# A four-layer transformer block on eight cores: the last gate two chunks ahead, and filler products in two more places

## The chip, the cores and the metric

The kernel runs on the 8 cores of one Trainium2 chip, as one program on each core; the cores do not exchange data. Pairs of cores share one of four sequences of 256 tokens: both compute the first four layers for all 256 tokens, and in the fifth and sixth layer each core keeps its own 128 tokens. The metric is the device time of the slowest core in microseconds (us). Inside a core there are TensorE (PE in the profile; PEld is its weight load), VectorE (DVE), ScalarE (ACT), GpSimd (POOL) and SyncE (SP), which issues the DMA transfers. They run at their own pace and wait for each other on semaphores.

## The reference

```
x = x + 0.5 * moe(layernorm(x))          # 16 experts of width 176, 4 per token, and a shared one of width 352
x = x + rope_attention(layernorm(x))     # 16 heads of 16, causal
x = x + 0.5 * moe(layernorm(x))          # the same weights
x = x + 0.5 * lora_experts(layernorm(x)) # 8 low-rank experts, 2 per token
x = x + landmark_attention(layernorm(x)) # 16 query heads, 8 key heads, top-k landmark mask
x = x + 0.5 * lora_experts(layernorm(x))

def moe(x):                              # combine: gate weight of each expert, or 0
    h1 = einsum('td,eid->tei', x, W1)
    h3 = einsum('td,eid->tei', x, W3)
    g = silu(h1) * h3 * combine[:, :, None]
    y = einsum('tei,edi->td', g, W2)
    z = (silu(x @ Ws1.T) * (x @ Ws3.T)) @ Ws2.T
    return y + z
```

## The kernel before

**Numbers in two halves.** A float32 operand of the MoE is split into a bf16 part (`_hi`) and the bf16 rest (`_lo`), and a product is three bf16 products: hi by hi, hi by lo and lo by hi.

**An MoE layer.** The hidden width of all experts is cut into 25 chunks of 128 (`CH`; 0 to 2 are the shared expert, `SC` = 3). For each chunk TensorE computes h1 and h3 (`up`, or in the first MoE `up_high` and `up_low`; line 600) into one of 4 PSUM banks. ScalarE applies silu (`silu`, line 534). VectorE multiplies by h3 (`gated`, line 410) and by the gate weights of the token (`combined`, line 415) to give g. ScalarE makes ghi (`high`, line 543), VectorE makes glo (`gated_low`, line 422), and TensorE multiplies ghi and glo by the second weights (`down`, line 652, six products of 256 columns, three for each tile of 128 tokens). `down` of a chunk stands some chunks behind its `up` (`LAG` = 4 in the first MoE, 6 in the second).

**The order at the end.** Each engine runs its list in the order in which the functions below write it; nothing sorts it. VectorE writes `combined(n)`, `gated_low(n - 1)`, `gated(n + 2)` in turn, ScalarE `silu(n + 2)`, `high(n)`. For chunk 24, the last, both make an exception: `silu(24)` and `gated(24)` stand where n is 23. On TensorE the last chunks are held back: the loop ends with `up_low(24)`, and then come the `down` products of chunks 20 to 24 (`HELD` = 5), the first tile's ahead of the second's. In the first MoE two chunks' second-tile products stand ahead of chunk 24's first (`BETWEEN`). The first tile's result then goes to VectorE's statistics of the next layernorm (line 296).

**The first MoE** also prepares the weights. They come by DMA chunk by chunk, ScalarE makes w_hi (line 1501), GpSimd makes w_lo (line 1477), and `up_low` and `down` wait for it.

**Filler products.** `keep_warm(n)` (line 323) issues n bf16 products of 512 columns whose results are overwritten by the real work that follows. Eleven stand at the very start, on zeros, and others at places with idle time on TensorE.

**The landmark attention** works in four units of four heads (`core_tensor`, j = 0 to 3). A unit has scores, a row maximum on VectorE (line 792), exponentials on ScalarE (832), eight transposes on TensorE (`transpose_P`, 911) into two PSUM banks, the split into PT_hi on ScalarE (841) and PT_lo on VectorE (798), and the product with the values (`weigh`, 933 to 937). A bank m waits until PT_lo of bank m - 3 is made.

Of the kernel before, what the change touches and what calls it, by code (L numbers as in the profile page):

```python
# [27 lines left out]
NT = SEQ // P  # L28
# [6 lines left out]
CH = SC + E * I // P  # L35
# [6 lines left out]
WARM_START = 11  # L42
WARM_COPY = 1
WARM_TILE = 2
WARM_CHUNK, WARM_WEIGH, WARM_GATE = 2, 2, 6
WARM_ROPE = 3, 2, 4, 4
WARM_MARK = 2, 4, 6
AHEAD = 2, 2
COMB_AT = 5, 8
LAG = 4, 6  # L50
HELD = 5
BETWEEN = 2, 0
SLOTS = 4
G_SLOTS = 5

# [71 lines left out]
def build(nc, x_in, gate_in, wall_in, wmisc_in, cf_in, cb_in, out):  # L127
    with ExitStack() as ctx:
# [33 lines left out]
        zeros = AQ[:, 0:P + 512]  # L162
# [210 lines left out]
        def moe_vector(dve, S, src, ready, order=range(NT), split_high=lambda: None, split_low=lambda: None):  # L373
# [58 lines left out]
            for n in range(SC, CH):  # L432
                combined(n)
                if n > SC:
                    gated_low(n - 1)
                if n + ahead < CH - 1:
                    gated(n + ahead)
                elif n == CH - 2:
                    gated(CH - 1)
                if S is moe[0] and n == LOW_BY_VECTOR - 5:  # L440
                    later_low(LOW_BY_VECTOR)
            gated_low(CH - 1)
# [67 lines left out]
        def moe_scalar(act, S, split):  # L510
            ahead = AHEAD[moe.index(S)]

            nc.scalar.preload_act_table(ACT.Sigmoid)
            if S is moe[0]:
                act.wait_ge(ld_ident, 16)
                nc.scalar.activation(ident2, ident, ACT.Copy, scale=2.0).then_inc(ident2_set, 1)
            if S is moe[1]:
                for k, q in enumerate(rope_core.order):
                    act.wait_ge(S["xn"], (1, 3)[k])
                    nc.scalar.activation(tile(x, q), rope_core.psP[q], ACT.Copy).then_inc(rope["x_new"], 1)  # L520
            split(range(0, 1))
            for k in range(KT):
                act.wait_ge(S["tp"], k + 1)
                if k:
                    act.wait_ge(S["xtf"], 1)
                nc.scalar.activation(tile(xT_hi, k, SEQ), moe_psT[k][:, 0:SEQ], ACT.Copy).then_inc(S["xhi"], 1)  # L526
            split(range(1, EARLY))
            act.wait_ge(S["logits"], 1)
            nc.scalar.activation(score[:, :], psG[:, 0:NT * E], ACT.Sigmoid).then_inc(S["score"], 1)
            nc.scalar.preload_act_table(ACT.Silu)  # L530

            def silu(n):
                act.wait_ge(S["up"], n + 1)
                nc.scalar.activation(silu_s[n % SLOTS], h1(n), ACT.Silu).then_inc(S["silu"], 1)  # L534

            def high(n):
                if n < SC:
                    act.wait_ge(S["h_free"], n + 1)
                else:
                    act.wait_ge(S["g"], n - SC + 1)  # L540
                if n >= G_SLOTS:
                    act.wait_ge(S["down"], n - G_SLOTS + 1)
                nc.scalar.activation(ghi_s[n % G_SLOTS], g_s[n % SLOTS], ACT.Copy).then_inc(S["ghi"], 1)  # L543

            def split_for(n):
                split(range(EARLY + 1 + n + (n > 0), EARLY + 3 + n))

            silu(0)
            split(range(EARLY, EARLY + 1))
            for n in range(SC):  # L550
                silu(n + 1)
                high(n)
                split_for(n)
            for n in range(SC + 1, SC + ahead):
                silu(n)
                split_for(n - 1)
            for n in range(SC, CH):
                if n + ahead < CH - 1:
                    silu(n + ahead)
                high(n)  # L560
                if n == CH - 2:
                    silu(CH - 1)
                split_for(n + ahead - 1)

        def moe_tensor(pe, S):
            lag = LAG[moe.index(S)]

            def add_x(tiles=range(NT)):

# [76 lines left out]
            def down(c, tiles=range(NT)):  # L646
# [3 lines left out]
                for q in tiles:  # L650
# [3 lines left out]
                                              stop=(c == CH - 1 and n == 2), skip_group_check=True)  # L654
                    if c == CH - 1:
                        mm.then_inc(S["y"], 1)
                if c < CH - HELD:
                    mm.then_inc(S["down"], 1)

            first_up()  # L660
            for c in range(CH):
                if S is moe[0]:
# [17 lines left out]
                        down(c - lag)  # L680
                elif c >= lag:
                    down(c - lag)
            for c in range(CH - lag - (S is moe[0]), CH - HELD):
                down(c)
            held, between = range(CH - HELD, CH - 1), BETWEEN[moe.index(S)]
            for c in held:
                down(c, (0,))
            for c in held[:between]:
                down(c, (1,))
            down(CH - 1, (0,))  # L690
            for c in (*held[between:], CH - 1):
                down(c, (1,))

        psQKT = [bank[k].bitcast(BF16) for k in (1, 7, 6, 0)]
# [160 lines left out]
        def core_tensor(pe, S, C, mask_of, w_proj, lead, add_x):  # L859
# [40 lines left out]
                mm.then_inc(S["S"], 1)  # L900

            def transpose_P(j):
                pe.wait_ge(S["P"], j + 1)
                for k, m in C.pt_banks(j):
                    if m >= 3:
                        pe.wait_ge(S["PT_lo"], m - 2)
                    else:
                        taken((0, 2, 3)[m])
                    for c in range(4):
                        at = (k * 4 + c) * P  # L910
                        mm = nc.tensor.transpose(psPT[m % 3][:, c * P:(c + 1) * P], Pr[j % 2][:, at:at + P], ident)  # L911
                    mm.then_inc(S["PT"], 1)
# [713 lines left out]
```

## Time and profile before

| | |
|---|---|
| median of 3 runs (lowest, highest) | 203.29 us (202.43, 203.48) |
| the profiled execution: time, span of the slowest core | 203.5 us, 201.6 us |
| spans of the 8 cores in it | 201.6 us (core 0), 200.2 us (core 4), the others 198.9 to 199.3 us |
| mean granted clock of TensorE | 0.983 (core 0), 0.991 (core 4), the others 0.996 to 1.000 |
| TensorE busy on the slowest core | 182.5 us (91%) |
| VectorE, ScalarE, GpSimd busy | 135.2, 106.5, 64.3 us |

The span runs from the first to the last instruction of a core; the time is 1.9 us more. A row of the timeline is: start in us, duration in us, engine, line of the kernel, operation, output<-input, shapes, and xN where N alike were merged; brackets at its end give the idle time of the engine before it and who ended that.

### The profile page before, as it was taken

The page shows a single profiled execution, that of the slowest core. Times are in us where ns is not written, and L with a number is a line of the kernel's source. Part 1 is how long each engine was busy: PE and PEld are TensorE (multiplying, and loading weights), DVE is VectorE, ACT ScalarE, POOL GpSimd, SP SyncE. Part 2 cuts the span into 40 slices and gives each one's busy share as a digit, 9 for nine tenths or more (in the row PEclk, how much of TensorE's full clock was granted, in tenths as well). Part 3 has the DMA queues.
Part 4 walks back from the last instruction along what each step waited for, and adds up shares of the span by engine and source line. Part 5 has one row for each costly group of instructions (what it writes and reads, how often), then busy time and mean ns, then how long its engine had stood idle before and what let it go on. Part 6 is the DMA issues. An engine that isn't in the chain of part 4 may idle for free.

```text
span 201.6 us, 4246 instructions; the slowest of 8 cores (198.9 to 201.6 us)
## 1 busy us (share of the span) xinstructions
PE 182.5 (91%) x1590; PEld 140.2 (70%) x1598; DVE 135.2 (67%) x372; ACT 106.5 (53%) x249; POOL 64.3 (32%) x96
## 2 busy tenths in 40 slices
PE   7599999999996999898999999999998789897883
PEld 2268888888884454577588888888886547466651
DVE  2396879757676679997558377555556578788352
ACT  2377786767532587997445154242335115498220
POOL 2199999999970105000100000000001023800010
PEclk9969999999999999999999999999999999999799
DMA  4999988999200000000000000000000000000000
GB/s 78 282 268 343 313 263 182 225 275 301 92 0 3 0 0 0 5 0 3 0 5 0 3 0 0 3 0 0 5 0 0 3 0 0 0 0 3 5 0 26
DMA packets 4772, 13.54 MB, mean 67 GB/s; under 512 B 656, under 2 KB 1296, under 8 KB 4624
## 3 DMA queue, kind: packets, MB, share of 16 engines
q1 hardware_dynamic: 4752, 13.27, 23.5%
q8 instruction: 13, 0.21, 0.4%
q14 instruction: 7, 0.06, 0.1%
HBM read 13.14 MB, written 0.13 MB: 66 GB/s over the span
## 4 chain that ended last, share of the span: by engine, by line
PE 68%; DVE 14%; ACT 8%; issue 4%; DMA 3%; POOL 1%; SPq 1%; DVEq 0%; ACTq 0%
PE pp L600 31%; PE pp L652 14%; PE pp L323 4%; DMA scratch<-in_wall 3%; PE pp L1079 3%; ACT scratch L832 3%; ACT scratch L841 2%; DVE scratch L798 2%; PE pp L1411 2%; DVE nmax L792 2%; PE pp L953 1%; PE pp L868 1%; PE pp L898 1%; DVE glo L422 1%; PE pp L911 1%
## 5 line engine op out<-in xcount | busy, mean ns | idle before, releaser
L600 PE MATMUL pp<-xT_hi,w_hi 128*128 128x256 bf16 x200 | 50.6, 275 | 2.1 <-ACT xT_hi L526 1.7
L1477 POOL TENSOR_TENSOR w_lo<-scratch,w_hi 128x256 bf16<-128x256 f32 x70 | 49.8, 748 | 4.1 <-ACT w_hi L1501 4.1
L600 PE MATMUL pp<-xT_lo,w_hi 128*128 128x256 bf16 x200 | 50.6, 277 | 0.0
L600 PE MATMUL pp<-xT_hi,w_lo 128*128 128x256 bf16 x200 | 42.3, 273 | 0.4 <-POOL w_lo L1477 0.3
L534 ACT ACTIVATE silu<-pp 128x256 f32<-128x256 f32 x50 | 18.8, 379 | 30.1 <-PE pp L600 30.0
L410 DVE TENSOR_TENSOR QKT<-silu,pp 128x256 f32<-128x256 f32 x44 | 18.5, 420 | 22.2 <-ACT silu L534 21.9
L285 POOL TENSOR_TENSOR lnt<-lnt 128x2 f32<-128x2 f32 (+1 forms) x5 | 3.4, 681 | 91.4 <-DVE lnt L299 61.5
L652 PE MATMUL pp<-w_hi,ghi 128*128 128x256 bf16 x100 | 27.2, 272 | 2.4 <-DVE glo L422 2.4
L543 ACT ACTIVATE ghi<-g 128x256 bf16<-128x256 f32 x50 | 20.6, 411 | 13.5 <-DVE g L415 10.2
L422 DVE TENSOR_TENSOR glo<-g,ghi 128x256 bf16<-128x256 f32 x50 | 26.1, 522 | 2.1 <-ACT ghi L543 1.8
L652 PE MATMUL pp<-w_hi,glo 128*128 128x256 bf16 x100 | 27.2, 272 | 0.0
L652 PE MATMUL pp<-w_lo,ghi 128*128 128x256 bf16 x100 | 27.2, 272 | 0.0
L600 PEld LDWEIGHTS pp<-xT_hi,w_hi 128*128 128x128 bf16 x200 | 19.5, 99 | 5.8 <-ACT xT_hi L526 2.8
L600 PEld LDWEIGHTS pp<-xT_lo,w_hi 128*128 128x128 bf16 x200 | 19.8, 100 | 3.0 <-DVE xT_lo L400 0.4
L1501 ACT ACTIVATE w_hi<-scratch 128x768 bf16<-128x768 f32 x24 | 19.9, 833 | 3.6 <-DMA scratch<-in_wall 3.6
L415 DVE TENSOR_TENSOR g<-QKT,pp 128x256 f32<-128x256 f32 x44 | 18.3, 415 | 5.2 <-PE pp L674 5.2
L600 PEld LDWEIGHTS pp<-xT_hi,w_lo 128*128 128x128 bf16 x200 | 19.6, 98 | 3.1 <-POOL w_lo L1477 0.9
L832 ACT ACTIVATE scratch<-pp,nmax 128x256 f32<-128x256 f32 (+1 forms) x48 | 17.5, 492 | 2.6 <-DVE nmax L792 2.6
L323 PE MATMUL pp<-w_hi 128*128 128x512 bf16 x56 | 15.7, 393 | 0.6 <-issue 0.4
L792 DVE TENSOR_REDUCE nmax<-pp 128x4 f32<-128x1024 f32 (+1 forms) x12 | 12.4, 1040 | 2.8 <-PE pp L898 2.6
L911 PE MATMUL pp<-cf,scratch 128*128 128x128 f32 x80 | 12.4, 285 | 1.6 <-DVE scratch L798 1.5
L798 DVE TENSOR_TENSOR scratch<-pp,scratch 128x512 bf16<-128x512 f32 x20 | 13.0, 684 | 0.8 <-ACT scratch L841 0.6
(200 smaller groups left out, 289.3 us busy)
## 6 DMA issues: line engine op xcount, KB each, us to landing
scratch<-in_wall SPq DMA_DIRECT2D x25, 384.0 KB, 7.4
wm<-in_wmisc SPq DMA_DIRECT2D x1, 2312.0 KB, 13.6
cf<-in_const_f SPq DMA_DIRECT2D x1, 353.0 KB, 6.1
x<-in_x SPq DMA_DIRECT2D x2, 128.0 KB, 2.1
cb<-in_const_bf SPq DMA_DIRECT2D x1, 224.0 KB, 7.1
out<-x_own SPq DMA_DIRECT2D x1, 128.0 KB, 1.7
cf<-in_const_f SPq DMA_DIRECT2D x1, 72.0 KB, 4.5
gate<-in_gate SPq DMA_DIRECT2D x1, 16.0 KB, 5.8
```

Of the source, the lines that this page charges most:

```text
L323: nc.tensor.matmul(ps, src[:, 0:P], src[:, P:P + 512], start=True, stop=True)
L410: nc.vector.tensor_tensor(u_s[n % (2 * SLOTS)], silu_s[n % SLOTS], h3(n), ALU.mult).then_inc(S["h_free"], 1)
L415: nc.vector.tensor_tensor(g_s[n % SLOTS], u_s[n % (2 * SLOTS)], psC, ALU.mult).then_inc(S["g"], 1)
L422: nc.vector.tensor_tensor(glo_s[s], g_s[n % SLOTS], ghi_s[s], ALU.subtract).then_inc(S["glo"], 1)
L534: nc.scalar.activation(silu_s[n % SLOTS], h1(n), ACT.Silu).then_inc(S["silu"], 1)
L543: nc.scalar.activation(ghi_s[n % G_SLOTS], g_s[n % SLOTS], ACT.Copy).then_inc(S["ghi"], 1)
L600: return nc.tensor.matmul((h1(c), h3(c))[m], w[:, at], xs[:, k * SEQ:(k + 1) * SEQ], start=first, stop=last, skip_group_check=(c == 0 or S ...
L652: mm = nc.tensor.matmul(psY[q], tile(g[s], q, P), w[:, at], start=False, stop=(c == CH - 1 and n == 2), skip_group_check=True)
L798: nc.vector.tensor_tensor(PT_lo[m % 4], psPT[m % 3], PT_hi[m % 4], ALU.subtract).then_inc(S["PT_lo"], 1)
L832: e = nc.scalar.activation(Pr[q][:, (2 * a + c) * nk:(2 * a + c + 1) * nk], psS[q][:, a * 512 + c * nk:a * 512 + (c + 1) * nk], ACT.Exp, b ...
L1477: nc.gpsimd.tensor_tensor(w_lo[:, at], tile(w_stage[c % STAGES], m), w_hi[:, at], ALU.subtract).then_inc(w_lo_done, 1)
L1501: nc.scalar.activation(w_hi[:, c * CW:(c + 1) * CW], w_stage[c % STAGES], ACT.Copy).then_inc(w_hi_done, 1)
```

## The change

Three things are changed. The exceptions for chunk 24 go: on ScalarE `silu(24)` now stands ahead of `high(22)`, and on VectorE `gated(24)` ahead of `combined(23)`, in both MoEs. The first MoE holds back two chunks instead of five (`HELD` = 2, 5); chunks 20 to 22 do both tiles at once, and `BETWEEN` goes. And `keep_warm` is called in two more places: four products ahead of the first MoE's first `up` product, and one product ahead of the transposes of each unit of the landmark attention whose first bank is 3 or more, which are units 2 and 3.

```diff
-WARM_CHUNK, WARM_WEIGH, WARM_GATE = 2, 2, 6
+WARM_CHUNK, WARM_WEIGH, WARM_GATE, WARM_FIRST, WARM_UNIT = 2, 2, 6, 4, 1
...
-HELD = 5
-BETWEEN = 2, 0
+HELD = 2, 5
...
                 combined(n)
                 if n > SC:
                     gated_low(n - 1)
-                if n + ahead < CH - 1:
+                if n + ahead < CH:
                     gated(n + ahead)
-                elif n == CH - 2:
-                    gated(CH - 1)
...
             for n in range(SC, CH):
-                if n + ahead < CH - 1:
+                if n + ahead < CH:
                     silu(n + ahead)
                 high(n)
-                if n == CH - 2:
-                    silu(CH - 1)
                 split_for(n + ahead - 1)
...
-                if c < CH - HELD:
+                if c < CH - last_held:
                     mm.then_inc(S["down"], 1)
 
+            if S is moe[0]:
+                keep_warm(WARM_FIRST, bank[4], zeros)
             first_up()
...
-            for c in range(CH - lag - (S is moe[0]), CH - HELD):
+            for c in range(CH - lag - (S is moe[0]), CH - last_held):
                 down(c)
-            held, between = range(CH - HELD, CH - 1), BETWEEN[moe.index(S)]
-            for c in held:
-                down(c, (0,))
-            for c in held[:between]:
-                down(c, (1,))
-            down(CH - 1, (0,))
-            for c in (*held[between:], CH - 1):
-                down(c, (1,))
+            for q in range(NT):
+                for c in range(CH - last_held, CH):
+                    down(c, (q,))
...
             def transpose_P(j):
+                m = C.pt_banks(j)[0][1]
+                if m >= 3 and C.qtiles == 1:
+                    pe.wait_ge(S["PT_lo"], m - 2)
+                    keep_warm(WARM_UNIT, psPT[m % 3])
                 pe.wait_ge(S["P"], j + 1)
```

In the second MoE TensorE's order stays as it was: five chunks were held there before, with nothing between.

The first place is the end of the first MoE on ScalarE (the second MoE's reads the same). silu0, ghi2, ghi3 and ghi4 are chunks 24, 22, 23 and 24. Before:

```order
L534 ACTIVATE silu3<-pp1 128x256
L543 ACTIVATE ghi1<-g1 128x256
L543 ACTIVATE ghi2<-g2 128x256
L543 ACTIVATE ghi3<-g3 128x256
L534 ACTIVATE silu0<-pp0 128x256
L543 ACTIVATE ghi4<-g0 128x256
```

and after:

```order
L531 ACTIVATE silu3<-pp1 128x256
L540 ACTIVATE ghi1<-g1 128x256
L531 ACTIVATE silu0<-pp0 128x256
L540 ACTIVATE ghi2<-g2 128x256
L540 ACTIVATE ghi3<-g3 128x256
L540 ACTIVATE ghi4<-g0 128x256
```

The silu of the last chunk moved ahead of two splits. The second place is the same stretch on VectorE; QKT<-silu0 is `gated(24)`, g3 and g0 are `combined(23)` and `combined(24)`. Before:

```order
L422 TENSOR_TENSOR glo1<-g1,ghi1 128x256
L415 TENSOR_TENSOR g3<-QKT,pp2 128x256
L422 TENSOR_TENSOR glo2<-g2,ghi2 128x256
L410 TENSOR_TENSOR QKT<-silu0,pp0 128x256
L415 TENSOR_TENSOR g0<-QKT,pp2 128x256
L422 TENSOR_TENSOR glo3<-g3,ghi3 128x256
L422 TENSOR_TENSOR glo4<-g0,ghi4 128x256
```

and after:

```order
L421 TENSOR_TENSOR glo1<-g1,ghi1 128x256
L409 TENSOR_TENSOR QKT<-silu0,pp0 128x256
L414 TENSOR_TENSOR g3<-QKT,pp2 128x256
L421 TENSOR_TENSOR glo2<-g2,ghi2 128x256
L414 TENSOR_TENSOR g0<-QKT,pp2 128x256
L421 TENSOR_TENSOR glo3<-g3,ghi3 128x256
L421 TENSOR_TENSOR glo4<-g0,ghi4 128x256
```

The last gate moved ahead of chunk 23's combination and of chunk 22's rest. The third place is TensorE at the start of the first MoE; w_hi by xT_hi is the first `up` product, x by ident2 adds the residual. After:

```order
L342 MATMUL pp0<-cf,xn 128x128 x2
L572 MATMUL pp3<-x,ident2 128x256 x2
L322 MATMUL pp2<-AQ 128x512 x4
L595 MATMUL pp0<-xT_hi,w_hi 128x256 x2
L595 MATMUL pp0<-xT_hi,w_lo 128x256 x2
```

The four products on AQ, which holds zeros at that time, are new between the residual and the first product.

## Rows read from the trace of the kernel before

**Rows 1.** Page, part 2: TensorE's granted clock in 40 slices of the span.
```profile
PEclk9969999999999999999999999999999999999799
```

**Rows 2.** Spans of the cores and their mean granted clock.
```profile
core 0: 201.6 us, clock 0.983
core 1: 198.9 us, clock 0.999
...
core 4: 200.2 us, clock 0.991
```

**Rows 3.** Stages of core 0; columns: busy us of each engine, PEclk, DMA.
```profile
8.00:11.00 3.00, 1.17 (x8) 0.68 (x9) 1.54 (x3) 1.39 (x3) 1.85 (x3) 1.00 0.98 298
12.00:15.00 3.00, 3.00 (x13) 1.61 (x14) 2.72 (x10) 2.77 (x5) 3.00 (x5) 0.50 0.92 246
...
186.00:189.00 3.00, 2.78 (x31) 2.14 (x31) 1.50 (x3) 0.60 (x1) 0.00 (x0) 0.50 0.01 3
```

**Rows 4.** Timeline of TensorE at the start of core 1.
```profile
1.25 4.87 PE L323 MATMUL pp<-AQ 128*128 128x512 bf16 x11 [1.25 <-DVE AQ L1527]
...
8.33 1.91 PE L577 MATMUL pp<-x,ident 128*128 128x256 f32 x4
10.03 0.63 PE L600 MATMUL pp<-xT_hi,w_hi 128*128 128x256 bf16 x2
```

**Rows 5.** Timeline of TensorE at core 0's first product.
```profile
9.40 0.39 PE L600 MATMUL pp<-xT_hi,w_hi 128*128 128x256 bf16 x2 [1.74 <-ACT xT_hi L526]
```

**Rows 6.** The same on core 2, fourth product.
```profile
9.84 0.28 PE L600 MATMUL pp<-xT_hi,w_lo 128*128 128x256 bf16 x1 [0.34 <-POOL w_lo L1477]
```

**Rows 7.** Timeline of GpSimd on core 0.
```profile
9.15 49.84 POOL L1477 TENSOR_TENSOR w_lo<-scratch,w_hi 128x256 bf16<-128x256 f32 x70 [4.13 <-ACT w_hi L1501]
```

**Rows 8.** Timeline of GpSimd on core 1.
```profile
8.73 49.87 POOL L1477 TENSOR_TENSOR w_lo<-scratch,w_hi 128x256 bf16<-128x256 f32 x70 [1.92 <-ACT w_hi L1501]
```

**Rows 9.** Core 1, the end of its first MoE.
```profile
58.02 0.61 PE L600 MATMUL pp<-xT_hi,w_lo 128*128 128x256 bf16 x4 [0.24 <-POOL w_lo L1477]
...
62.82 0.43 DVE L296 BATCH_NORM_STATS2 stats<-pp 128x6 f32<-128x256 f32 x1 [1.08 <-PE pp L652]
```

**Rows 10.** Core 4, first statistics after its first MoE.
```profile
62.83 0.43 DVE L296 BATCH_NORM_STATS2 stats<-pp 128x6 f32<-128x256 f32 x1 [1.08 <-PE pp L652]
```

**Rows 11.** Core 0, the end of its first MoE.
```profile
59.17 0.60 PE L600 MATMUL pp<-xT_hi,w_lo 128*128 128x256 bf16 x4
...
59.80 0.42 DVE L422 TENSOR_TENSOR glo<-g,ghi 128x256 bf16<-128x256 f32 x1
...
60.14 0.41 DVE L415 TENSOR_TENSOR g<-QKT,pp 128x256 f32<-128x256 f32 x1
...
60.91 0.36 ACT L534 ACTIVATE silu<-pp 128x256 f32<-128x256 f32 x1
...
62.10 0.99 DVE L422 TENSOR_TENSOR glo<-g,ghi 128x256 bf16<-128x256 f32 x2
...
62.66 0.27 PE L652 MATMUL pp<-w_hi,ghi 128*128 128x256 bf16 x1 [1.14 <-DVE glo L422]
...
64.17 0.43 DVE L296 BATCH_NORM_STATS2 stats<-pp 128x6 f32<-128x256 f32 x1 [1.08 <-PE pp L652]
```

**Rows 12.** Core 0, the end of its second MoE.
```profile
148.56 0.27 PE L600 MATMUL pp<-xT_hi,w_lo 128*128 128x256 bf16 x1
...
149.59 0.42 ACT L543 ACTIVATE ghi<-g 128x256 bf16<-128x256 f32 x1 [1.06 <-PE pp L652]
...
149.91 0.37 ACT L534 ACTIVATE silu<-pp 128x256 f32<-128x256 f32 x1
...
152.76 0.43 DVE L296 BATCH_NORM_STATS2 stats<-pp 128x6 f32<-128x256 f32 x1 [0.67 <-PE pp L652]
```

**Rows 13.** Core 0, unit 3 of the landmark attention.
```profile
184.16 1.66 ACT L841 ACTIVATE scratch<-pp 128x512 bf16<-128x512 f32 x3
...
184.42 0.66 PE L911 MATMUL pp<-cf,scratch 128*128 128x128 f32 x4
```

More of the change, by code:

```diff
@@ L557, in moe_scalar @@
             for n in range(SC, CH):
-                if n + ahead < CH - 1:
+                if n + ahead < CH:
                     silu(n + ahead)
                 high(n)
-                if n == CH - 2:
-                    silu(CH - 1)
                 split_for(n + ahead - 1)
         def moe_tensor(pe, S):
-            lag = LAG[moe.index(S)]
+            lag, last_held = LAG[moe.index(S)], HELD[moe.index(S)]
             def add_x(tiles=range(NT)):
```

## Prediction

> **What bounds the kernel now.** I read the page first, then the cores, then the end of each stage in the timeline. TensorE is busy for 91% of the span, so the two MoEs are its own work, and what can be won is clock and waits. Part 2 of the page shows a granted clock below full in two places, near 12 to 15 us and near 186 to 189 us [rows 1]; the stages say 0.50 there, the lower of its two levels (1.2 against 2.4 GHz), with TensorE busy for all of 3.00 and for 2.78 of 3.00 us [rows 3]. Before the first fall it was busy for only 1.17 of 3.00 us.
>
> The cores run one program, yet not all have these falls: core 1, with a mean clock of 0.999, needs 198.9 us, core 4 (0.991) 200.2, core 0 (0.983) 201.6 [rows 2]. The metric is the slowest, so it pays for the falls. Core 4's first MoE ends as early as core 1's, at 62.83 and 62.82 us [rows 9, 10]. From there core 4 needs 137.4 us (200.2 - 62.8), core 1 136.1, core 0 137.4 (201.6 - 64.17) [rows 2, 11]. So the fall in the landmark attention costs 1.3 us, on two cores of eight.
>
> The first MoE of core 1 is bound by GpSimd at its end: w_lo runs without a gap for 49.87 us to 58.60 [rows 8], and chunk 24's low products wait 0.24 us for it [rows 9]. On core 0 GpSimd ends at 9.15 + 49.84 = 58.99 [rows 7], and TensorE does those products at 59.17 [rows 11], with no wait noted: there TensorE, slowed by the early fall, is the late one.
>
> Both MoEs end in one pattern. TensorE stands idle for 1.14 us before chunk 23's first product, waiting for its rest (glo) [rows 11]. That rest is late because silu(24) starts only at 60.91, though its input was ready at 59.17 + 0.60 = 59.77: it stands behind high(22) and high(23). In the second MoE the input is ready at 148.56 + 0.27 = 148.83, and silu(24) starts at 149.91, behind a high(23) that waited for TensorE until 149.59 [rows 12].
>
> **The gates.** I work the new order out from e, the end of chunk 24's up products. Durations are 0.37 us for a silu and 0.42 for a high or a rest [rows 11, 12]; VectorE starts such an operation 0.34 us after the one before (59.80 to 60.14) [rows 11]; a hand-over between these two engines takes about 0.03. Then silu(24) runs from e + 0.03 to e + 0.40, gated(24) starts at e + 0.43, combined(23) at e + 0.77, the rest of 22 at e + 1.11, combined(24) at e + 1.45 and ends at e + 1.87; high(24) ends at e + 2.32, and glo(24) at e + 2.77. TensorE takes it 0.14 later (62.10 + 0.42 = 62.52 to 62.66), and the last of three products, 0.11 apart ((0.61 - 0.27) / 3), ends 0.22 + 0.27 later [rows 9, 11]. The statistics start at e + 3.45.
>
> Before, they started at 62.82 on core 1, where e is 58.02 + 0.61 = 58.63: e + 4.19 [rows 9]. On core 0 it was e + 4.40 (64.17 - 59.77). So the first MoE wins 0.74 us where GpSimd sets e, up to 0.95 where TensorE does. What gets later: high(22) and high(23) now stand behind silu(24), so glo(22) ends at e + 1.53 instead of about e + 1.12, and down(22) starts 0.4 later. It is not on the path, since glo(24) at e + 2.77 still comes last; TensorE has about 0.7 us idle there. The second tile is done 0.66 us after the first (six products by 0.11), and VectorE's first tile keeps it busy longer, so it follows.
>
> In the second MoE e is 148.83 and the statistics come at e + 3.45 = 152.28 instead of 152.76 [rows 12]: 0.48 us. TensorE has held products to cover the later glo(22). Bounds of both gates: nothing, if a hand-over that I took at 0.03 is ten times that in each of four steps, and 1.7 us (0.95 + 0.75, with the second MoE's idle time wholly gone). I take 0.74 + 0.48 = 1.2.
>
> **Four products ahead of the first product.** At full clock such a product takes 0.21 us (half of what follows), together 0.9; at the lower level 4.87 / 11 = 0.43, together 1.7. The eleven at the start of core 1 run at the lower level; the clock rises later, and the page prints full clock where it has no record yet [rows 4]. On core 0 the four fall into 1.74 us of idle time [rows 5] and cost nothing. On core 2 TensorE waits 0.34 us for GpSimd's w_lo at the fourth product [rows 6] and again a little later, so most of 0.9 us is taken up. On core 1 there is no cover: the residual's products run from 8.33, slow (1.91 us for 4), and the first product follows at once at 10.03 [rows 4]. There I take 1.2 us, between 0.9 and 1.7, as its clock rises soon after; less GpSimd's 0.24 of wait, chunk 24 comes 1.0 us later.
>
> What they give: on core 0, if the early fall goes, e is no longer TensorE's but GpSimd's, 0.03 us after its end: 59.02 instead of 59.77, and the first MoE ends at 59.02 + 3.45 = 62.47 instead of 64.17, a gain of 1.7 with the gate in it. If the fall stays, only the gate's 0.95 is left. The fall itself is bounded by 0 and half of the 3 us at 0.50, 1.5 us [rows 3]; the rest of the 1.7 is the gate.
>
> The Trainium skill ("TensorE: Matmul & The Clock Gate", Part 1) says that the chip's look at TensorE's activity runs freely and does not start anew with a kernel, so that the same program changes its clock at different points from run to run. The trace agrees: of eight cores with one program, cores 0 and 4 show the late fall, core 0 alone the early one, and the other six have means of 0.996 or more (the table of the profile) [rows 2]. By that rule curing core 0 alone would be worth little, since the next execution has its falls elsewhere; what counts is whether any of the eight still has one.
>
> **One product ahead of units 2 and 3.** Each is 0.21 us on TensorE behind the wait for PT_lo. In unit 3 the transposes started at 184.42 and took 0.66, to 185.08; ScalarE takes them as the third of three splits from 184.16, thus at 184.16 + 2 x 0.55 = 185.26 [rows 13]. With the product they end at 185.29: 0.03 us late, and the second bank waits for VectorE anyway. Cost 0 to 0.4 us (both products on the path); I take 0. Gain: 1.3 us on a core that would fall. They add work just before the place where the clock fell at 184 to 186, where TensorE had small transposes and gaps.
>
> **Sum**, against the profiled execution (span 201.6, time 203.5; the median of the runs is 203.29). Core 0: 201.6 - 1.7 (first MoE) - 0.48 - 1.3 = 198.1. Core 1: 198.9 + 1.0 - 0.95 - 0.48 = 198.5 (TensorE now sets e there). The other clean cores lie up to 0.4 us above core 1: 199.3 - 1.2 = 198.1. The slowest is at about 198.5, with 1.9 us around it 200.4 us. The two bounds: all falls and costs gone, core 1 with 198.9 - 0.95 - 0.48 = 197.5, thus 199.4 and a little less where the weights land early; nothing but part of the gates, 203.
>
> **Rivals.** (a) One fall is left on some core: the four products end before core 0's TensorE has its thin stretch from 8 to 11 us, or a fall comes in another stage. For it: only idle time from 7.7 to 8.5 is filled, and between the first products gaps remain. Against it: on seven of eight cores the clock held over the same stretch without help. Time: 198.1 + 1.3 = 199.4, and up to 199.9 if it is the late-starting core: 201.3 to 201.8.
> (b) Neither filler holds the clock. Then core 0 keeps both falls and wins 0.95 + 0.48: 201.6 - 1.4 = 200.2, thus 202.1. For it: one product of 0.21 us is small against 3 us. Against it: core 1 passed the same units with nearly the same work, so little is missing.
> (c) The gates win nothing, because the earlier silu(24) keeps ScalarE and VectorE waiting for TensorE and glo(22) becomes what down waits for; the fillers then give half: about 203.
> (d) Slower: the four products stand on the path at the lower clock, 1.7 us, on a core whose clock rises late, and the same core still falls in both attentions (1.3 each) and early (1.3). 198.9 + 1.5 - 1.4 + 3.9 = 202.9, thus 204.8. It decides from three falls on one core on; core 0 has two today.
>
> **Numbers.** Forecast 200.4 with 0.50, (a) 0.28, (b) 0.10, (c) 0.08, (d) 0.04. A change below 0.5%, about 1 us, can't be told from none here: faster means below 202.3, slower above 204.3. The forecast, (a) and all of (b) but a little are faster: 0.87; same: (c) and the rest, 0.09; slower: 0.04. The range is 199.3 to 202.2.
>
> **What would show it.** At both MoEs' ends silu starts within 0.1 us of the last up product's end, TensorE's wait of 1.14 us for glo shrinks below 0.5, and the statistics start 3.4 to 3.5 us after that end; over 4 would prove the gates wrong. On core-0-like cores the fillers lie in idle time, and no stage from 12 to 190 us shows a granted clock of 0.50 on any core. A fall in the landmark units on one core would prove (a) or (b), and clean clocks with a span above 200 would mean that the fillers cost what I put at nothing.

## The result and the profile after

The changed kernel needs 200.5 us (median of 7 runs, 200.06 to 224.97), the kernel before in the same session 203.48 (7 runs, 202.43 to 204.41). The ratio is 0.985, with a 95% interval of 0.981 to 0.989. Measured twice more beside the experiments it was 199.97 us and 0.990 (0.985 to 0.995), and 200.49 us and 0.988 (0.984 to 0.993). The slower executions of either kernel (219.72 and 224.97 here; the median of the other five is 200.3) are left out of the ratios and of the tables below.

The profiled execution of the changed kernel took 200.5 us with a span of 198.6, so again 1.9 us lie around the span. First its cores, the rows that answer to [rows 2], and the clock of the page that answers to [rows 1]:

```profile
core 0: 198.4 us, clock 1.000
core 1: 197.5 us, clock 0.998
core 2: 197.2 us, clock 0.999
...
core 6: 198.6 us, clock 0.991
...
PEclk9889999999999999999999999999999999999999
```

The spans are closer together than before (197.2 to 198.6 instead of 198.9 to 201.6), and the clock is lowered only in the first slices. Core 6 has one fall, none has two.

Next the end of core 6's first MoE, in the timelines of TensorE, ScalarE and VectorE (start, busy us, engine, line, tiles), to be laid beside [rows 11]. The line numbers moved by a few: products are now L595, down L647, silu L531, rest L421, statistics L295.

```profile
59.02 0.60 PE L595 MATMUL pp<-xT_hi,w_lo 128*128 128x256 bf16 x4
59.66 0.38 ACT L531 ACTIVATE silu<-pp 128x256 f32<-128x256 f32 x1 [0.40 <-PE pp L595]
60.07 0.42 DVE L409 TENSOR_TENSOR QKT<-silu,pp 128x256 f32<-128x256 f32 x1
60.41 0.41 DVE L414 TENSOR_TENSOR g<-QKT,pp 128x256 f32<-128x256 f32 x1
61.08 0.41 DVE L414 TENSOR_TENSOR g<-QKT,pp 128x256 f32<-128x256 f32 x1
61.31 0.27 PE L647 MATMUL pp<-w_hi,ghi 128*128 128x256 bf16 x1 [0.28 <-DVE glo L421]
61.41 0.99 DVE L421 TENSOR_TENSOR glo<-g,ghi 128x256 bf16<-128x256 f32 x2
63.07 0.43 DVE L295 BATCH_NORM_STATS2 stats<-pp 128x6 f32<-128x256 f32 x1 [0.67 <-PE pp L647]
```

With e = 59.62 the silu starts at e + 0.04 (worked out: 0.03), gated(24) at e + 0.45 (0.43), combined(23) at e + 0.79 (0.77), combined(24) at e + 1.46 (1.45). The last rest ends at 62.40, e + 2.78 (2.77), and the statistics start at e + 3.45 (3.45). TensorE's wait of 1.14 us for a rest, which stood ahead of chunk 23's first product, is gone there (chunk 23 starts at 61.97, right behind the product before it). The 0.28 in the rows is a wait for the rest of chunk 22, which comes later now, at e + 1.54 (60.74 + 0.42 = 61.16). The second MoE's statistics follow its e by 3.45 as well, in these rows of the same core:

```profile
147.76 0.38 ACT L531 ACTIVATE silu<-pp 128x256 f32<-128x256 f32 x1 [1.28 <-PE pp L595]
...
151.17 0.43 DVE L295 BATCH_NORM_STATS2 stats<-pp 128x6 f32<-128x256 f32 x1 [0.67 <-PE pp L647]
```

The stretches between these places take the same time on every core, so a core's span is a sum of five parts. e1 and e2 are the ends of chunk 24's up products in the two MoEs, s1 and s2 the first statistics behind them (us, each read from the core's timeline):

| core | GpSimd's last w_lo ends | e1 | s1 - e1 | e2 - s1 | s2 - e2 | end - s2 | span |
|---|---|---|---|---|---|---|---|
| before, 0 | 58.99 | 59.77 | 4.40 | 84.66 | 3.93 | 48.83 | 201.6 |
| before, 1 | 58.59 | 58.63 | 4.20 | 84.69 | 3.93 | 47.45 | 198.9 |
| before, 4 | 58.29 | 58.43 | 4.40 | 84.67 | 3.93 | 48.81 | 200.2 |
| after, 0 | 59.21 | 59.36 | 3.45 | 84.67 | 3.45 | 47.42 | 198.4 |
| after, 2 | 58.09 | 58.23 | 3.45 | 84.67 | 3.45 | 47.43 | 197.2 |
| after, 6 | 58.85 | 59.62 | 3.45 | 84.65 | 3.45 | 47.42 | 198.6 |

So of 201.6 - 198.6 = 3.0 us between the two slowest cores, 0.95 + 0.48 come from the gates, 1.4 from the tail, which has no late fall now, and 0.15 from e1 (rounding left aside). In the changed kernel a span is e1 + 139.0, and e1 is GpSimd's end plus 0.04 to 0.15 us unless TensorE is late. On core 6 it is 0.77 late. Here is why, in the stage and TensorE's timeline at its start:

```profile
8.00:11.00 3.00, 3.00 (x10) 1.67 (x9) 2.37 (x4) 1.41 (x4) 2.24 (x4) 0.54 1.01 316
...
8.04 1.71 PE L572 MATMUL pp<-x,ident 128*128 128x256 f32 x4
9.54 1.91 PE L322 MATMUL pp<-AQ 128*128 128x512 bf16 x4
11.25 0.59 PE L595 MATMUL pp<-xT_hi,w_hi 128*128 128x256 bf16 x2
```

The clock fell at the beginning of this stage (granted 0.54 in it), the four fillers (L322) ran at the lower level for 1.91 us, and the first product came at 11.25, not at 8.3 to 9.2 as on the six other cores whose clock rose early. Core 0's clock rose late, as core 1's did before [rows 4], and its first product came at 11.18.

### The profile page after: what moved, and what is told of

Its sections match the earlier page's. It is cut to its first block, busy times and chain, and to the rows that moved or that the text cites. A ratio compares the mean times of both kernels' runs of the same rounds, so it can differ in the third digit from the quotient of the medians.

```text
span 198.6 us, 4255 instructions; the slowest of 8 cores (197.2 to 198.6 us)
## 1 busy us (share of the span) xinstructions
PE 181.7 (92%) x1596; PEld 140.1 (71%) x1604; DVE 135.6 (68%) x372; ACT 106.5 (54%) x249; POOL 64.4 (32%) x96
## 4 chain that ended last, share of the span: by engine, by line
PE 70%; DVE 14%; ACT 8%; issue 4%; DMA 2%; POOL 1%; SPq 0%; DVEq 0%; ACTq 0%; POOLq 0%
PE pp L595 31%; PE pp L647 15%; PE pp L322 4%; PE pp L1072 3%; ACT scratch L821 3%; ACT scratch L830 2%; DVE scratch L787 2%; DMA x<-in_x 2%; PE pp L1404 2%; DVE nmax L781 2%; PE pp L946 1%; PE pp L857 1%; PE pp L887 1%; PE pp L572 1%; PE pp L904 1%
## 5 line engine op out<-in xcount | busy, mean ns | idle before, releaser
L595 PE MATMUL pp<-xT_hi,w_hi 128*128 128x256 bf16 x200 | 50.1, 274 | 0.4 <-DVE QKT L409 0.3
L595 PE MATMUL pp<-xT_lo,w_hi 128*128 128x256 bf16 x200 | 49.5, 273 | 0.0
L595 PE MATMUL pp<-xT_hi,w_lo 128*128 128x256 bf16 x200 | 42.1, 273 | 0.0
L531 ACT ACTIVATE silu<-pp 128x256 f32<-128x256 f32 x50 | 18.9, 379 | 30.5 <-PE pp L595 30.4
L647 PE MATMUL pp<-w_hi,ghi 128*128 128x256 bf16 x100 | 27.2, 272 | 1.0 <-DVE glo L421 0.8
L647 PE MATMUL pp<-w_hi,glo 128*128 128x256 bf16 x100 | 27.2, 272 | 0.0
L647 PE MATMUL pp<-w_lo,ghi 128*128 128x256 bf16 x100 | 27.2, 272 | 0.0
L421 DVE TENSOR_TENSOR glo<-g,ghi 128x256 bf16<-128x256 f32 x50 | 26.5, 530 | 0.9 <-ACT ghi L540 0.5
L595 PEld LDWEIGHTS pp<-xT_hi,w_hi 128*128 128x128 bf16 x200 | 19.5, 98 | 4.0 <-issue 1.1
L595 PEld LDWEIGHTS pp<-xT_hi,w_lo 128*128 128x128 bf16 x200 | 19.6, 98 | 2.4
L595 PEld LDWEIGHTS pp<-xT_lo,w_hi 128*128 128x128 bf16 x200 | 19.6, 99 | 2.3
L322 PE MATMUL pp<-w_hi 128*128 128x512 bf16 x58 | 15.6, 379 | 0.4 <-issue 0.2
L904 PE MATMUL pp<-cf,scratch 128*128 128x128 f32 x80 | 11.9, 277 | 1.5 <-DVE scratch L787 1.4
```

Source lines behind the costliest of these rows:

```text
L322: nc.tensor.matmul(ps, src[:, 0:P], src[:, P:P + 512], start=True, stop=True)
L421: nc.vector.tensor_tensor(glo_s[s], g_s[n % SLOTS], ghi_s[s], ALU.subtract).then_inc(S["glo"], 1)
L595: return nc.tensor.matmul((h1(c), h3(c))[m], w[:, at], xs[:, k * SEQ:(k + 1) * SEQ], start=first, stop=last, skip_group_check=(c == 0 or S ...
L647: mm = nc.tensor.matmul(psY[q], tile(g[s], q, P), w[:, at], start=False, stop=(c == CH - 1 and n == 2), skip_group_check=True)
```

## The experiments

Kernels that stand together shared a chip and their runs of the kernel before: first no_first, no_unit, gates_only and fillers_only, then after_again (the changed kernel once more), new_gate_old_hold, old_gate_new_hold and start14, then first8 and first2, last eight and gaps. The column us is the median of a kernel's executions. "Slowest" is the mean over them of the slowest core's span, "clean" the mean span of the cores with a mean clock of at least 0.994, "fall" the share of cores with a mean clock between 0.976 and 0.994 (a profile shows one stretch of about 3 us at 0.50 there, or two).

| kernel | us | ratio (95%) | slowest | clean | fall |
|---|---|---|---|---|---|
| before (74 runs, the four sets) | 202.2 to 203.6 | | 200.6 | 198.6 | 176 of 592 |
| after | 200.3 | 0.985 (0.981-0.989) | 198.4 | 197.6 | 8 of 40 |
| after_again | 200.0 | 0.990 (0.985-0.995) | 198.1 | 197.3 | 5 of 48 |
| no_first | 200.4 | 0.992 (0.988-0.996) | 198.7 | 197.2 | 21 of 96 |
| no_unit | 200.2 | 0.990 (0.988-0.993) | 198.3 | 197.2 | 19 of 96 |
| gates_only | 200.3 | 0.992 (0.989-0.996) | 198.4 | 197.2 | 26 of 80 |
| fillers_only | 201.3 | 0.998 (0.995-1.002) | 199.7 | 198.6 | 5 of 88 |
| new_gate_old_hold | 200.5 | 0.991 (0.988-0.995) | 198.7 | 197.7 | 13 of 96 |
| old_gate_new_hold | 201.5 | 0.998 (0.993-1.002) | 199.9 | 198.3 | 4 of 80 |
| start14 | 201.6 | 0.995 (0.991-0.998) | 199.3 | 197.2 | 10 of 88 |
| first8 (the changed kernel again) | 200.5 | 0.988 (0.984-0.993) | 198.6 | 197.7 | 7 of 48 |
| first2 | 200.5 | 0.988 (0.983-0.993) | 198.6 | 197.5 | 9 of 40 |
| eight | 200.5 | 0.987 (0.984-0.991) | 198.5 | 197.4 | 2 of 48 |
| gaps | 200.9 | 0.990 (0.987-0.994) | 199.1 | 197.7 | 4 of 48 |

**The gates without the fillers, and the fillers without the gates.** The first keeps the new gates and the new hold, the second is the kernel before with both fillers.

```diff
-WARM_CHUNK, WARM_WEIGH, WARM_GATE, WARM_FIRST, WARM_UNIT = 2, 2, 6, 4, 1
+WARM_CHUNK, WARM_WEIGH, WARM_GATE, WARM_FIRST, WARM_UNIT = 2, 2, 6, 0, 0
```

> Only the order of the last gate and the number of chunks held back are changed; no new filler product. My theory: 1.2 to 1.4 us are won at the two MoEs' ends and the falls stay as they were: about 202.0 us, ratio 0.991 to 0.995. Rival (gates alone make the whole gain): 0.985. Rival (the gates win nothing): 1.000.

> The kernel before with the filler products in the two new places and with its old order of gates and held chunks. My theory: the late fall goes, the early one for the most part: 201.7 to 202.5 us, ratio 0.990 to 0.995; gates and fillers add up to the change's 0.985. Rival (gates alone): 1.000 or a little above. The fillers in the units cost nothing on a core without a fall.

The gates alone give a kernel as fast as the changed one: clean cores fall from 198.6 to 197.2, by 1.4 us, which is the 0.95 + 0.48 of the table above, and the slowest stands at 198.4, where the changed kernel has 198.1 to 198.6. I had expected about 202.0 us with the falls as they were, and it was 200.3: 1.4 of the 2.2 us (200.6 - 198.4) are the gates' on every core, and the rest is that the falls in the landmark attention are gone, which no experiment here explains. By ratios the gates alone have 0.992 against 0.985 to 0.990. But the two kernels were not measured in one set, and the kernel before itself lay between 202.2 and 203.6 us from set to set, so these ratios don't show a gain of the fillers and don't exclude one of some tenths of a us either. The fillers alone give 0.998 with an interval that holds 1: not to be told from nothing, though the slowest core's mean is 0.9 us lower. The gates' 2.2 us and the fillers' 0.9 don't add up: the changed kernel has 2.0 to 2.5.

**One filler at a time.** no_first sets WARM_FIRST to 0, no_unit sets WARM_UNIT to 0 and drops the earlier wait for PT_lo.

> The changed kernel without the four filler products ahead of the first MoE's first product; the rest of the change is in. My theory: these four hold the clock only on cores where it is already up and the data are late, and on cores whose clock is still low when the residual's products run they stand on the path (1.1 to 1.7 us). The two sides about cancel: ratio to the kernel before 0.984 to 0.990, cores that have a fall at the start lose up to 1 us there. Rival (the gates make all of the gain): 0.985 as well. Rival (the four are what cures core 0's early fall of before): a slowest span of 199.2 or more, ratio 0.990 to 0.995.

> The changed kernel without the one filler product (and the early wait before it) in the landmark attention's units 2 and 3. My theory: the late fall of 1.3 us comes back on some cores, one in eight or so, thus in about half of the executions on the slowest core: ratio 0.987 to 0.992, and among the cores' mean clocks some of about 0.98 to 0.99 with a span 1.3 us longer. Rival (gates alone): 0.985, no more falls than with them.

Neither differs from the changed kernel by as much as the intervals, nor from gates_only, which ran beside them. The return of the late fall that I expected for no_unit did not come. For the unit's filler the tail (end - s2) tells more: 47.42 to 47.45 on all eight cores of the changed kernel, 47.41 to 47.63 without it, 47.41 to 47.69 in first2, which has it. So it costs nothing. No core of no_unit or gates_only had a fall in the landmark attention, though neither has the unit's filler; of 8 profiled cores of the kernel before two had one [rows 2, 3], of the 104 of all other kernels none. That the unit's filler cured it isn't shown.

For the first product, no_first's profile shows what the four fillers don't cover. Core 5: its stages, TensorE's timeline, and the end of its first MoE:

```profile
8.00:11.00 3.00, 1.96 (x16) 1.47 (x17) 2.33 (x4) 1.68 (x4) 2.64 (x4) 1.00 0.97 323
12.00:15.00 3.00, 3.00 (x14) 1.78 (x13) 2.47 (x13) 2.92 (x5) 3.00 (x5) 0.50 0.93 302
...
8.61 0.39 PE L595 MATMUL pp<-xT_hi,w_hi 128*128 128x256 bf16 x2 [0.71 <-ACT xT_hi L523]
9.71 0.28 PE L595 MATMUL pp<-xT_hi,w_lo 128*128 128x256 bf16 x1 [0.34 <-POOL w_lo L1470]
11.75 0.57 PE L595 MATMUL pp<-xT_lo,w_hi 128*128 128x256 bf16 x2 [0.29 <-DVE xT_lo L399]
...
59.12 0.60 PE L595 MATMUL pp<-xT_hi,w_lo 128*128 128x256 bf16 x4
```

TensorE is busy for 1.96 of the 3.00 us ahead of the fall, with gaps before the first product and between the products. It ends at e1 = 59.73, 1.49 behind GpSimd's 58.24. The changed kernel fills only the first of these gaps, and in its second profile a core fell all the same, core 7 of after_again, with e1 = 59.60 and GpSimd's end at 58.03:

```profile
8.00:11.00 3.00, 2.09 (x17) 1.47 (x17) 2.33 (x4) 1.61 (x4) 2.64 (x4) 1.00 0.97 304
12.00:14.50 2.50, 2.50 (x12) 1.45 (x11) 1.96 (x8) 2.47 (x5) 2.50 (x4) 0.50 0.98 284
...
7.10 1.03 PE L322 MATMUL pp<-AQ 128*128 128x512 bf16 x4
8.61 0.39 PE L595 MATMUL pp<-xT_hi,w_hi 128*128 128x256 bf16 x2 [0.49 <-ACT xT_hi L523]
```

Over all profiled executions the falls between 10.7 and 11.9 us hit 1 core of 64 in kernels with four or eight fillers and 5 of 32 in kernels with none. Those that began at 7.4 to 8.3 us hit 3 of 64 with and 1 of 32 without.

What such an earlier fall costs depends on the fillers. Without them (no_first, core 4, fallen at 7.4) and with four (first8, core 5, fallen at 8.1), in TensorE's timeline (one core each, and their falls lie 0.7 us apart, which may be part of the difference):

```profile
10.01 0.63 PE L595 MATMUL pp<-xT_hi,w_hi 128*128 128x256 bf16 x2
...
57.92 0.60 PE L595 MATMUL pp<-xT_hi,w_lo 128*128 128x256 bf16 x4
```

```profile
11.40 0.44 PE L595 MATMUL pp<-xT_hi,w_hi 128*128 128x256 bf16 x2
...
59.06 0.60 PE L595 MATMUL pp<-xT_hi,w_lo 128*128 128x256 bf16 x4
```

The first core has e1 = 58.52 with GpSimd's end at 58.48, so its fall cost nothing. The second has 59.66 against 58.87. In the changed kernel's own profile core 6 was 0.77 behind GpSimd, in after_again core 1 0.78. A clock that rises late does the same: without fillers the first product stands at 9.99 and 9.53 and e1 is 0.15 and 0.05 behind GpSimd (gates_only, cores 0 and 6), with them it stands at 10.97 and 10.89 and e1 is 0.77 and 0.68 behind (old_gate_new_hold, core 2; first8, core 3).

All these cores fit one estimate: from its first product on TensorE alone takes 47.8 to 48.4 us to e1 if the clock does not fall after it (59.66 - 11.40 = 48.26; 59.05 - 10.89 = 48.16; 58.91 - 10.97 = 47.94; core 4 of the kernel eight below, 59.45 - 11.67 = 47.78), and GpSimd ends at about 58.2 on its own. So a first product before 9.8 to 10.4 is free, and each later tenth is paid. The fillers trade a rarer fall of 0.7 to 1.5 us against up to 0.8 us on slow starters, and the slowest core's mean shows no balance either way.

**Other numbers of fillers.** first2 has WARM_FIRST = 2. first8 was meant to have 8, but its file came without the edit: its profile shows four (x4), and it is read here as one more measurement of the changed kernel. eight is the kernel with eight.

> The changed kernel with two fillers instead of four ahead of the first MoE's first product. Theory (fillers trade a rarer fall for path time on late cores): late-rise cores 0.4 us earlier than with four, falls between the 10 to 17% with four and the 20% without, cores at full clock at 197.2 to 197.5; slowest span 198.0 to 198.6, time 199.9 to 200.5, not to be told from four or from none. Rival (the four are a needless cost): slowest span under 198, time 199.7 or less. Rival (four is what holds the clock): falls on over 20% of the cores, slowest span 198.8 or more.

> The changed kernel with eight fillers instead of four ahead of the first MoE's first product. Theory (the four fillers lie in idle time on most cores, and on the path only where TensorE's clock rose late or fell early): the four more take 4 x 0.21 = 0.9 us at full clock and more at half; since a core of the changed kernel with an early rise had its first product at 9.4 to 9.8 with TensorE done about 0.7 us ahead of GpSimd's copies at the end, the cores at full clock end at most 0.2 us later (mean of cores at full clock 197.3 to 197.8), the late-rise ones a full 0.9 to 1.7 us later, so the slowest core's span is 198.9 to 199.5 and the time 201.0 to 201.5. Falls before 12 us become rarer still, under 8% of the cores. Rival (fillers are hidden everywhere because GpSimd's copies end the stage): slowest span as in the changed kernel, 198.1 to 198.5, time 200.0 to 200.4. Rival (the cover is a cure): no falls and slowest span below 198.

> Really eight fillers ahead of the first MoE's first product (the run first8 had none of the edit: its profile shows four, and it is a repeat of the changed kernel). TensorE needs about 48.1 us from its first product to chunk 24's last up product when it sets the pace (48.2, 48.4 on late cores so far). Theory (GpSimd sets the end on cores with an early clock, TensorE on the late ones): with an early rise the first product moves from 8.3-9.2 to about 9.0-9.9, TensorE could be done at 57.1 to 58.0, no later than GpSimd (58.1 to 58.9): cores at full clock stay at 197.2 to 197.7. On a core whose clock rises late or falls at 8 us the first product comes 0.9 to 1.3 us later than with four, at 12.0 to 12.6, so it ends 1.5 to 2.1 us behind GpSimd, span 199.3 to 200; slowest core's mean 198.9 to 199.4, time 200.8 to 201.4. Rival (everything is hidden behind GpSimd): slowest as with four, 198.1 to 198.6. Rival (it cures the falls): slowest below 198.

With two, core 4 fell at 11.6, with e1 = 59.58 against 57.98. 9 of 40 cores fell, which the rival that takes four for what holds the clock also asks for (over 20%), but the slowest core's mean of 198.6 is the theory's. With eight, the cores with an early clock had their first product at 8.84 to 9.35 and stayed bound by GpSimd, as expected, and only 2 cores of 48 fell. Even a first product at 10.44 cost nothing (core 7, e1 58.22, GpSimd 58.07). The one late core paid half of what I had put down (1.5 to 2.1 us), in TensorE's timeline:

```profile
9.59 2.24 PE L322 MATMUL pp<-AQ 128*128 128x512 bf16 x8
11.67 0.38 PE L595 MATMUL pp<-xT_hi,w_hi 128*128 128x256 bf16 x2
```

Its clock rose at 10.3, while the fillers ran, so all eight took 2.24 us; e1 was 59.45, 0.78 behind GpSimd's 58.67. By its mean (198.5) the rival that takes the fillers for hidden is nearer than the theory (198.9 to 199.4). But neither number beats four, or none.

**Fillers in the gaps.** Two ahead of the first product, one ahead of each of the first two products with w_lo, one between the pairs with xT_lo.

```diff
+                            if k == 0 and w is w_lo:
+                                keep_warm(1, bank[4], zeros)
                             pe.wait_ge(done, 1 if w is w_hi else m + 1)
...
+                    if k:
+                        keep_warm(1, bank[4], zeros)
                     pe.wait_ge(S["xlo"], k + 1)
```

> Two fillers instead of four ahead of the first product, one ahead of each of the first two products with w_lo, where an early core waits 0.34 us for GpSimd, and one between the two pairs with xT_lo, where it waits 0.29: five in all, in the gaps ahead of which the falls at 10.7 to 11.9 us came. Theory (TensorE's thin stretch from 8 to 11.5 us makes those falls): none of them on the profiled cores, falls under 10% of all cores, cores at full clock at 197.2 to 197.5; late cores as with four (0.2 us more at most); slowest 198.0 to 198.4, time 199.9 to 200.3, 0 to 0.2% under the changed kernel. Rival (such a fall doesn't hang on 1 us of work there): over 15% of cores with a fall, slowest 198.4 to 198.8. Rival (the fillers delay the gate's logits and with them the combination weights): cores at full clock above 197.8.

No profiled core fell at 10.7 to 11.9, and 4 of 48 cores in all runs fell, which is what the theory of the thin stretch gives, but four with or without it would be no surprise either. Core 6 fell at 7.4 and ended 1.59 us behind GpSimd (59.88 against 58.29). Its first product came at 10.90, and from there TensorE took 48.98 us instead of the 47.8 to 48.4 above, as the three added products (0.21 us each) are on its path. And e2 - s1 is 85.02 instead of 84.67 on every core: first_up belongs to both MoEs, so the second got the three fillers too, on its path, for 0.35 us. I had left that out. With both, the slowest core is at 199.1, and this kernel is no gain.

**Gate or hold.** The change also moves the last products of the first MoE: HELD goes from 5 chunks with two second-tile chunks between (BETWEEN) to 2. new_gate_old_hold puts this back in the first MoE, old_gate_new_hold puts back the gates.

```diff
-HELD = 2, 5
+HELD = 5, 5
+BETWEEN = 2, 0
...
-            for q in range(NT):
-                for c in range(CH - last_held, CH):
-                    down(c, (q,))
+            held, between = range(CH - last_held, CH - 1), BETWEEN[moe.index(S)]
+            for c in held:
+                down(c, (0,))
+            for c in held[:between]:
+                down(c, (1,))
+            down(CH - 1, (0,))
+            for c in (*held[between:], CH - 1):
+                down(c, (1,))
```

> The changed kernel with the first MoE's held chunks as before (five, the second-tile products of 20 and 21 ahead of chunk 24's first); the last gate stays two chunks ahead. My theory: glo(24) comes as early, but chunk 23's first product waits behind fewer products and chunk 24's behind the same, so the first tile is ready at e + 3.45 as well and the second 0.3 us later: the same time within 0.1 us (0.983 to 0.990). Rival (holding back fewer chunks is what brings the gain of the first MoE): its statistics stay at e + 4.19, 0.7 us more, ratio 0.987 to 0.993.

> The changed kernel with the last gate where it was (silu and gate of chunk 24 behind the splits of 22 and 23), two chunks held back. My theory: glo(24) again ends 0.5 us later in both MoEs, glo(22) earlier; the statistics start at e + 3.9 to e + 4.2 in the first MoE and 0.48 us later in the second, together 1.0 to 1.2 us more than the changed kernel: ratio 0.989 to 0.995, clean cores at 198.6 instead of 197.5. Rival (holding): 0.5 us more, only the second MoE's.

s1 - e1 is 3.86 with the old hold, neither the 3.45 of my theory nor the rival's 4.19, and 3.99 with the old gates (on seven cores). So the hold gives 0.41 us (3.86 - 3.45, and 4.40 - 3.99), the gates 0.54 (3.99 - 3.45, and 4.40 - 3.86), and they add up to 0.95. In the second MoE s2 - e2 is 3.45 with the old hold and 3.93 with the old gates, so its 0.48 is the gates' alone. TensorE's timeline of new_gate_old_hold, core 2 (e1 = 57.89), shows where the 0.41 lie, with the statistics behind:

```profile
60.24 0.27 PE L648 MATMUL pp<-w_hi,ghi 128*128 128x256 bf16 x1 [0.18 <-DVE glo L422]
...
60.57 0.27 PE L648 MATMUL pp<-w_hi,ghi 128*128 128x256 bf16 x1
...
61.22 0.27 PE L648 MATMUL pp<-w_hi,ghi 128*128 128x256 bf16 x1
...
61.75 0.43 DVE L296 BATCH_NORM_STATS2 stats<-pp 128x6 f32<-128x256 f32 x1 [1.08 <-PE pp L648]
```

Chunk 24's rest is ready at e + 2.77 = 60.66 and could be taken at 60.80, but the six second-tile products of BETWEEN stand from 60.57 to 61.22 ahead of it: 0.42 us. In the kernel before they were cover for the longer wait, and with the earlier gate they are what is late.

**More fillers at the very start** (WARM_START 14 for 11, WARM_FIRST 0).

> A try at a better place: the four products ahead of the first product are left out, and the eleven at the very start become fourteen, so that they fill the wait for x instead. My theory: on cores whose x lands late the clock no longer stays low or falls early; on cores whose x lands early the transposes start up to 1.1 us later, covered by the wait for the first weights. Ratio 0.980 to 0.986, fewer cores with a fall than with the four. Rival: a fall near 11 us comes as in the kernel without the four (on 3 of 8 cores of its profile), 0.988 to 0.992.

The clean cores are as fast as gates_only's, 197.2, but core 6 fell at 11.9 all the same (e1 = 59.88, GpSimd 58.29). The ratio is 0.995 instead of the 0.980 to 0.986 of my theory, and that is not the fillers' doing as far as the runs show: 16 of 88 cores, in 7 of 11 executions, ran at the third clock level told of below, and in the other four the slowest core's mean is 198.3, as with gates_only. It beats nothing.

## Why the prediction came out as it did

The time (200.4 against 200.5) and the slowest span (198.5 against 198.6) came out; the route there did so only in part.

- **The gates' pattern** held link by link, to 0.02 us on ScalarE and VectorE, and so did the second MoE's 0.48. TensorE's longest noted wait for a rest fell from 1.14 to 0.28 (below 0.5, as the marker said), though the 0.28 is ahead of chunk 22 and not of 23. The terms listed up to the last product's end add up to e + 3.40 (2.77 + 0.14 + 0.22 + 0.27); the e + 3.45 holds a step of 0.05 to VectorE that the working does not name.
- **The first MoE's win of 0.74 was mis-sized.** I took e + 4.19 from core 1 and held it for what every core bound by GpSimd has. The other seven cores of before have 4.40, bound by GpSimd or not; core 4 could have told me, with its statistics at 62.83 [rows 10] and an e of 58.43. Core 1 was the exception because its TensorE stood waiting for 0.24 us ahead of chunk 24's low products [rows 9] while the splits queued ahead of silu(24) went on: silu(24) starts at e + 0.93 there and at e + 1.14 on core 0 [rows 11]. Of the 24 profiled cores with the old gates the four with such a wait show it (cores 1 and 4 of fillers_only 4.20, core 6 of old_gate_new_hold 3.78 instead of 3.99), and the other 20 do not. The win was 0.95 on seven of eight. And 0.41 of it came from the shorter hold, which my working didn't set apart. The sum then gave core 1, of all cores, the 0.95, though its own rows allow 0.74 (4.19 - 3.45): by its own terms it comes to 198.9 + 1.0 - 0.74 - 0.48 = 198.7, not 198.5.
- **Four fillers on a late-rising core: 1.0 us later was mis-sized.** The first product moved by 1.15 us (10.03 to 11.18), close to the 1.2 taken. But chunk 24 is bound by GpSimd, and I took the 0.24 us of wait in [rows 9] for all the slack there was; by the 48.1 us that TensorE needs alone it would have been done at 10.03 + 48.1 = 58.1, 0.5 ahead. Late cores with four fillers ended 0.15 to 0.77 behind GpSimd, late ones without 0.05 to 0.15, so the cost is 0 to 0.7. The price of one product at the lower level is a small slip: 4.87 / 11 is 0.44, not 0.43. Measured, the four at that level took 1.71 us to the next product's start (9.54 to 11.25), as the 1.7 taken.
- **"The early fall goes" failed as a rule.** Core 6 of the changed kernel's own profile fell at 8.25, with the fillers inside the fall, and core 7 of after_again at 11.4, with a 0.50 at 12 to 14.5 us that my marker excluded. Rival (a)'s reason, gaps that stay between the first products, is what the latter shows. Its time was wrong: it put 1.3 us, the price of a fall in the landmark attention, on top of the slowest of the other cores. The fallen cores were at 198.5 to 198.7, not 199.4. In the changed kernel's three profiles a fall at 7.7 to 8.3 us left TensorE only some 0.8 us behind GpSimd; the one at 11.4 cost more than 1.3 (1.58 behind instead of 0.04 to 0.15), but it hit a core whose GpSimd ended at 58.03, and such a core needs 197.1 us without a fall. That the slowest core of my sum and that of the run differ by 0.1 is therefore in part luck: mine was a late core at 198.9 + 1.0 - 1.4, the real one a fallen core at 59.62 + 139.0.
- **Curing core 0 alone is worth little**, as I argued from the Trainium skill ("TensorE: Matmul & The Clock Gate", Part 1) on a look that runs freely. The runs agree: the fallen core was 6 in one profile of the changed kernel, 1 and 7 in the other.
- **The unit's filler at no cost** held. Its gain of 1.3 us was seen in the profile, but it comes without the filler too. Cores with a mean clock of 0.976 to 0.986, as the two falls of core 0 give it, were 48 of 592 in the kernel before and 1 of 896 in all other kernels, gates_only with none of 80 included. Why each of these edits ends them is open. The gap of 1.14 us at the MoEs' ends can't be the only reason: fillers_only keeps it, and has no such core among its 88. That the fillers end these falls there and the gates end them in gates_only, each in its own way, is not excluded.
- **Rivals (b), (c) and (d)**: no kernel with the gates stood at 202 or above.

## What to carry to other kernels

Work a hand-over between engines out link by link from durations of the trace, and read the starting times of that chain on every core, not on one: that was worth 0.2 us here. When a late result comes earlier, the work that had been put ahead of it as cover becomes what it waits for, so move both together. Price a filler by who sets the end of its stage: where GpSimd does, idle time of TensorE is cheap, and so are a filler and a clock fall, but only up to TensorE's slack. A fall at 7.4 us without fillers cost nothing, while falls at 10.7 to 11.9 left TensorE 0.78 to 1.59 us behind GpSimd. The kernel with the gates alone was as fast as the one with both fillers.

## What the hardware showed that I had not expected

A third clock level. In fillers_only, old_gate_new_hold and start14 two cores of one die each ran at 0.81 from about 169 to about 200 us, and their tails were 49.8 to 50.1 us instead of 47.4. The stages of core 0 of fillers_only, then the last one on its neighbour, core 2:

```profile
100.00:168.00 68.00, 64.78 (x534) 54.41 (x533) 42.50 (x147) 25.41 (x69) 2.83 (x5) 1.00 0.00 1
172.00:180.00 8.00, 7.51 (x58) 3.47 (x58) 5.57 (x8) 4.70 (x12) 1.92 (x3) 0.81 0.00 0
...
190.00:196.00 6.00, 5.63 (x24) 3.37 (x25) 3.20 (x17) 1.02 (x3) 0.58 (x1) 0.81 0.00 0
```

```profile
190.00:196.00 6.00, 5.00 (x24) 2.86 (x24) 2.71 (x17) 1.30 (x4) 0.58 (x1) 1.00 0.00 0
```

It costs some 2.5 us, more than any fall. It was seen in the kernel before too (22 of 592 cores have a mean clock near 0.97), so the change isn't its cause. What sets it off was not tried. It also bears on the table of the experiments, as it raises the mean of the slowest core where it is frequent. Without the executions that have such a core, "slowest" is 200.5 for the kernel before, 198.3 for gates_only, no_first and start14, 199.4 for fillers_only and 199.2 for old_gate_new_hold; the changed kernel had none in 17 executions. The order of the kernels stays, but start14 joins the fast ones. The Trainium skill ("TensorE: Matmul & The Clock Gate", "Seeing it yourself") tells of a limiter at 13/16 of the clock, 0.8125, that takes a whole die once three of its cores run dense products. The level agrees with the 0.81. The place doesn't: all eight cores run products from 12 us on at 1.00, and core 2 of the same die keeps 1.00 beside core 0's 0.81.

The other is how little warns of a fall at 11 to 12 us. On core 5 of no_first TensorE had no idle gap above 0.71 us from 6.9 us to the fall at 11.83, and was busy for 1.96 of the 3.00 us from 8 to 11. Core 2 of the changed kernel, with the same waits of 0.34 and 0.29 us behind its first product at 8.34, kept its clock, and so did core 3 of the changed kernel and core 3 of gates_only, whose TensorE was busy for only 1.85 and 1.75 of the same 3.00 us.
